# First layer of a two-layer graph network: the sums over a span are shifted by one iteration, with spans of 41, 27, 20 and 13 pairs

**Profiler page.** One profiled execution on the slowest core, in us unless ns is written; L12 is line 12 of the kernel. 1 busy time (PEld: TensorE's weight loads), 2 busy tenths in 40 slices (PEclk: granted clock), 3 DMA queues, 4 the chain that ended last, 5 costly groups with the idle time before them and its releaser, 6 DMA issues. The chain is left out here.

```text
span 8809.8 us, 184173 instructions
## 1 busy us (share of the span) xinstructions
PE 6506.2 (74%) x46840; PEld 4550.3 (52%) x46840; DVE 5870.1 (67%) x21461; ACT 4881.0 (55%) x20823; POOL 6271.5 (71%) x6493
## 2 busy tenths in 40 slices
PE   3666666667767667757757888888888888888887
PEld 2333333334444344434445666666666666666666
DVE  6444444466666676657765777777777777777777
ACT  3666666656666566645503555555555555555555
POOL 3777777767777677767703777777777777777776
PEclk6666666667676677767758888888888888888888
DMA  4333333345555555555462222222222222222222
GB/s 153 106 110 103 105 110 104 104 136 147 156 144 154 154 156 146 143 144 137 125 146 59 44 42 44 43 43 43 43 43 43 43 43 43 43 43 43 43 43 47
DMA packets 998337, 798.56 MB, mean 91 GB/s; under 512 B 620649, under 2 KB 897370, under 8 KB 993414
## 3 DMA queue, kind: packets, MB, share of 16 engines
q1 hardware_dynamic: 583808, 508.28, 22.6%
q0 software_dynamic: 209152, 149.21, 7.6%
q10 hardware_dynamic: 205306, 140.17, 5.2%
HBM read 463.72 MB, written 335.39 MB: 91 GB/s over the span
## 5 line engine op out<-in xcount | busy, mean ns | idle before, releaser
L1169 POOL DMA_INDIRECT hs<-h_tab,idx_sb x3232 | 3065.4, 948 | 1314.0 <-issue 931.3
L866 POOL DMA_INDIRECT binned<-load_b,where x3232 | 3175.2, 982 | 1112.2 <-issue 968.8
L1213 PE MATMUL paths_ps<-w_sb,hid_sb 65*128 65x256 f32 x6472 | 1789.9, 425 | 591.5 <-DVE parts L1303 577.9
L1223 PE MATMUL acc_ps<-parts,onehot 128*128 128x248 f32 x6464 | 1794.6, 430 | 70.6 <-DVE parts L1303 70.4
L1213 PEld LDWEIGHTS paths_ps<-w_sb,hid_sb 65*128 65x128 f32 x6472 | 1314.6, 210 | 997.8 <-DVE parts L1303 797.9
L1184 ACT ACTIVATE scaled<-hs,sh_sb 128x32 f32<-128x32 f32 x3232 | 773.6, 310 | 1815.7 <-DMA hs<-h_tab,idx_sb 1775.2
L1223 PEld LDWEIGHTS acc_ps<-parts,onehot 128*128 128x128 f32 x6464 | 1440.9, 224 | 318.7 <-DVE parts L1303 96.9
L621 PEld LDWEIGHTS rank_ps<-in_bin,ones_b 128*128 128x128 bf16 x2424 | 239.1, 115 | 1788.4 <-DVE in_bin L820 1257.5
L621 PE MATMUL rank_ps<-in_bin,ones_b 128*128 128x294 bf16 (+2 forms) x2424 | 449.6, 309 | 920.6 <-DVE in_bin L820 920.0
L1286 DVE TENSOR_TENSOR prod<-paths_ps,scaled 128x256 f32<-128x256 f32 x2424 | 877.7, 418 | 321.5 <-ACT scaled L1184 321.4
L1191 ACT ACTIVATE dist<-iota_row,delta 128x128 f32<-128x128 f32 x3232 | 1020.1, 386 | 0.0
(11 more groups left out here) (181 smaller groups left out, 9085.3 us busy)
## 6 DMA issues: line engine op xcount, KB each, us to landing
hid_sb<-hidden SPq DMA_DIRECT2D x406, 256.0 KB
dig_sb<-digits SPq DMA_DIRECT2D x202, 512.0 KB
hidden<-hid ACTq DMA_DIRECT2D x202, 512.0 KB
feed<-binned SPq DMA_DIRECT2D x98, 800.0 KB, 5.9
binned<-load_b,where POOLq DMA_INDIRECT x3232
hs<-h_tab,idx_sb POOLq DMA_INDIRECT x3232, 2.3
binned<-zeros SPq DMA_DIRECT2D x40, 850.0 KB
binned<-zeros SPq DMA_DIRECT2D x28, 1050.0 KB
```

Of the source, the lines that this page charges most:

```text
L866: pool.indirect_dma_start(binned, bass.IndirectOffsetOnAxis(ap=where[:, c, t:t + 1], axis=0), load_b[:, c, t, :], None).then_inc(sent[c], 16)
L1169: pool.indirect_dma_start(hs[:, s, t, :], None, h2_tab, bass.IndirectOffsetOnAxis(ap=idx_sb[:, s, t:t + 1], axis=0)).then_inc(got[c], 16)
L1213: last = nc.tensor.matmul(paths_ps[:, c % 2, t, :], hid_sb[:, s, e:e + P], w3_sb[:], start=True, stop=True)
L1223: last = nc.tensor.matmul(acc_ps[:, s, 0:RC], onehot[:, c % 2, t, :], parts[:, c % 2, t, :], start=(q == 0 and t == 0), stop=(q == CH - 1 ...
```

**Old kernel.**

- time before, median of 3 runs: 8820.76 us (8814.54 to 8830.23)
- the profiled execution: its own time, its span: 8811.6 us, 8809.8 us
- busy share of the span: PE, DVE, ACT, POOL: 74%, 67%, 55%, 71%
- first and last scatter of `layer0` (L866): 163.3 us, 4407.1 us
- sums of the last span in `fold` (L941): 4421.8 us to 4579.2 us
- DMA over the span: 798.56 MB, 91 GB/s

**Computes.**

```python
src = jnp.concatenate([_s, _d, _loop])      # 412,500 edges
dst = jnp.concatenate([_d, _s, _loop])
_o = jnp.argsort(dst, stable=True)
src = src[_o]
dst = dst[_o]
...
def _L0_gnn_ref(u, weights, edge_index):
    row, col = (edge_index[0], edge_index[1])
    diff = u[col] - u[row]
    weighted_diff = weights[:, None] * diff
    laplacian = jax.ops.segment_sum(weighted_diff, row, num_segments=u.shape[0])
    return laplacian
...
edge_index = jnp.stack([src, dst])
h = jnp.maximum(_layernorm(x, axis=-1), 0.0)
x = x + _L0_gnn_ref(h, edge_weight, edge_index)
h = jnp.maximum(_layernorm(x, axis=-1), 0.0)
x = x + _L1_gnn_ref(h, edge_index, edge_attr_4, edge_attr_8, 12500, ...)
```

**Patch.** The spans become 41, 27, 20 and 13 pairs. The loop over spans becomes one over seven segments: the whole first span, and for each later span a segment of its first iteration alone and one of the rest. The first iteration of span k sums the last share of span k-2 (none in the second span); the iterations after it sum span k-1, whose own last share falls to the first iteration of span k+1. In the last span the 12 iterations after the first sum all of the third span (`folds` is 27, 20 and 12), still in 2, 2 and 3 blocks for each chunk, and nothing of the third span is left over. The last span's blocks are 204 instead of 208; `USED` is 1,244 of 1,280 rows of `sums_tab`, and the 36 rows that nothing fills are zeroed in the block `prepare`. The early load of `sums_a` is issued after the first iteration of the third and of the fourth span, and holds 4 groups of 128 instead of 5, so `sums_b` holds 6 instead of 5. The hunks of ScalarE, VectorE and GpSimd that repeat the same edit of the loops are cut.

```diff
--- before.py
+++ after.py
@@ -21,7 +21,7 @@
 CLEAR_Q = 44
 SENT0 = 16 * SLOTS // HALF_ROWS // BC
 LB = 8
-SHARES = (0.395, 0.275, 0.21)
+SHARES = (0.405, 0.265, 0.2)
 LAST = 4
 LO = 12
 HR = 64
@@ -70,13 +70,22 @@
     n_of = spans_of(G2)
     Q = len(n_of)
     start_of = [sum(n_of[:k]) for k in range(Q)]
-    each = [-(-(n_of[k] * 2 * GE // SLOTS + RM) // (n_of[k + 1] * BC)) for k in range(Q - 1)]
-    ch_of = [n_of[k + 1] * BC * each[k] for k in range(Q - 1)]
+    folds = [n_of[k + 1] - (k + 2 == Q) for k in range(Q - 1)]
+    each = [-(-(n_of[k] * 2 * GE // SLOTS + RM) // (folds[k] * BC)) for k in range(Q - 1)]
+    ch_of = [folds[k] * BC * each[k] for k in range(Q - 1)]
     least = sum(ch_of) + n_of[-1] * 2 * GE // SLOTS + RM
     NCH = -(-least // P) * P
     KT = NCH // P
-    ch_of.append(NCH - sum(ch_of))
+    ch_of.append(-(-(least - sum(ch_of)) // LAST) * LAST)
+    USED = sum(ch_of)
     first_ch = [sum(ch_of[:k]) for k in range(Q)]
+    segments = [(0, 0, n_of[0], None, 0, 0)]
+    folded_to = 0
+    for k in range(1, Q):
+        segments.append((k, 0, 1, k - 2 if k >= 2 else None, folded_to, n_of[k - 1] - 1))
+        folded_to += k >= 2
+        segments.append((k, 1, n_of[k] - 1, k - 1, folded_to, 0))
+        folded_to += n_of[k] - 1
     KA = (first_ch[1] // P, first_ch[2] // P - 1)
     TRASH = NCH + 16
     pieces = []
@@ -319,7 +328,10 @@
                 for tab in (h2_tab, agg_tab):
                     act.dma_start(tab[NP * C:NT, :].rearrange("(p c) f -> p (c f)", p=4),
                                   zeros[0:4, 0:TAIL // 4 * F]).then_inc(act_out, 16)
-                act.wait_ge(act_out, 16 * 3)
+                if USED < NCH:
+                    act.dma_start(sums_tab[USED:NCH, :].rearrange("k f -> (k f)").rearrange("(p c) -> p c", p=P),
+                                  zeros[:, 0:(NCH - USED) * FW]).then_inc(act_out, 16)
+                act.wait_ge(act_out, 16 * (3 + (USED < NCH)))
 
             @block.tensor
             def _(pe):
@@ -567,13 +579,13 @@
                     sp.dma_start(binned[bass.ds(first + j * (P * q), P * q), :].rearrange("(p q) f -> p (q f)", q=q),
                                  zeros[:].bitcast(bf16)[:, 0:q * PW]).then_inc(blank, 16)
 
-                for k in range(Q):
-                    first_i = sp.snap(R * start_of[k])
-                    fold_i = sp.snap(R * (start_of[k] - n_of[0]))
-                    with sp.Fori(0, R) as r, sp.Fori(0, n_of[k]) as j:
-                        i = first_i + r * n_of[k] + j
+                for k, at_j, n_j, f, at_f, in_f in segments:
+                    first_i = sp.snap(R * (start_of[k] + at_j))
+                    fold_i = sp.snap(R * at_f)
+                    with sp.Fori(0, R) as r, sp.Fori(0, n_j) as j:
+                        i = first_i + r * n_j + j
                         for s in range(2):
-                            g = (j + start_of[k]) * 2 + s
+                            g = (j + (start_of[k] + at_j)) * 2 + s
 
                             sp.wait_ge(msg_ready, (i * 2 + s - 1) * CH + AHEAD)
                             sp.wait_ge(where_ready, (i * 2 + s - 1) * CH + AHEAD)
@@ -589,25 +601,25 @@
                             base = sp.value_load(base_i[:, bass.ds(at, 1)], min_val=0, max_val=NT - P)
                             sp.dma_start(win_sb[:, s, :, :].rearrange("p k f -> p (k f)"), h1_tab[bass.ds(base, P), :]).then_inc(l0_in[s], 16)
 
-                            if k:
+                            if f is not None:
                                 if s == 0:
                                     for c in range(BC):
-                                        sp.wait_ge(sent[c], R * (start_of[k] * 16 * CT) + SENT0)
+                                        sp.wait_ge(sent[c], R * (start_of[f + 1] * 16 * CT) + SENT0)
                                         sp.sem_inc(passed, 1)
-                                    sp.wait_ge(blank, blanks_before(R, k))
+                                    sp.wait_ge(blank, blanks_before(R, f + 1))
                                     sp.sem_inc(passed, 1)
-                                n = each[k - 1] * HALF_B
-                                fi = fold_i + r * n_of[k] + j
+                                n = each[f] * HALF_B
+                                fi = fold_i + r * n_j + j
                                 sp.wait_ge(summed, (fi * 2 + s - 1) * HALF_B + 2 + HALF_B)
                                 sp.sem_inc(passed, 1)
-                                row = (j * 2 + s) * (n * SLOTS) + first_ch[k - 1] * SLOTS
+                                row = ((j + in_f) * 2 + s) * (n * SLOTS) + first_ch[f] * SLOTS
                                 sp.dma_start(feed[:, s, 0:n].rearrange("p k s f -> p k (s f)"),
                                              binned[bass.ds(row, n * SLOTS), :].rearrange("(k p s) f -> p k (s f)", p=P, s=SK)).then_inc(feed_in[s], 16)
                             if s == 0:
                                 if k == 0:
-                                    clear_rows(used * SLOTS, (ch_of[0] - n_of[0] * 2 * GE // SLOTS) * SLOTS, j)
+                                    clear_rows(used * SLOTS, (ch_of[0] - n_of[0] * 2 * GE // SLOTS) * SLOTS, j + at_j)
                                 if k + 1 < Q:
-                                    clear_rows(first_ch[k + 1] * SLOTS, ch_of[k + 1] * SLOTS, j)
+                                    clear_rows(first_ch[k + 1] * SLOTS, ch_of[k + 1] * SLOTS, j + at_j)
 
             @block.tensor
             def _(pe):
@@ -630,14 +642,15 @@
                                          start=False, stop=False, skip_group_check=True)
                     nc.tensor.matmul(ranks, rest_b[:], in_bin[:, c % 2], start=False, stop=False, skip_group_check=True)
 
-                for k in range(Q):
-                    for t in range(CT):
-                        nc.tensor.matmul(ranks[:, t, :], ident[:], base_slot[:, k, :], start=(t == 0), stop=False, skip_group_check=True)
-                    first_i = pe.snap(R * start_of[k])
-                    fold_i = pe.snap(R * (start_of[k] - n_of[0]))
-                    with pe.Fori(0, R) as r, pe.Fori(0, n_of[k]) as j:
-                        i = first_i + r * n_of[k] + j
-                        fi = fold_i + r * n_of[k] + j
+                for k, at_j, n_j, f, at_f, in_f in segments:
+                    if at_j == 0:
+                        for t in range(CT):
+                            nc.tensor.matmul(ranks[:, t, :], ident[:], base_slot[:, k, :], start=(t == 0), stop=False, skip_group_check=True)
+                    first_i = pe.snap(R * (start_of[k] + at_j))
+                    fold_i = pe.snap(R * at_f)
+                    with pe.Fori(0, R) as r, pe.Fori(0, n_j) as j:
+                        i = first_i + r * n_j + j
+                        fi = fold_i + r * n_j + j
                         for c in range(BC):
                             s, q = divmod(c, CH)
                             if q == 0:
@@ -662,8 +675,8 @@
                                     last = nc.tensor.matmul(picks[:, t, :], pick[:, c % 2, t, :], win_sb[:, s, a, :],
                                                             start=(a == 0), stop=(a == PARTS - 1))
                             last.then_inc(picked, 1)
-                            if k:
-                                m = each[k - 1]
+                            if f is not None:
+                                m = each[f]
                                 pe.wait_ge(low_ready, fi * BC + c + 1)
                                 pe.wait_ge(sums_ready, fi * BC + c + 1)
                                 for x in range(m):
...
@@ -738,27 +751,27 @@
                             if c:
                                 middle(c - 1)
 
-                            if k:
-                                m = each[k - 1]
+                            if f is not None:
+                                m = each[f]
                                 act.wait_ge(sums_out[c % 4], (fi * 2 + c // 4) * 16 + 16)
                                 act.wait_ge(summed, fi * BC + c + 1 + 2 + HALF_B)
                                 nc.scalar.activation(sums_sb[:, c % 4, 0:m, :].rearrange("p k f -> p (k f)"), sums_ps[:, c % 2, 0:m * FW],
                                                      ACT.Copy).then_inc(sums_ready, 1)
                                 act.wait_ge(sums_ready, fi * BC + c + 1 + 2)
-                                act.dma_start(sums_tab[bass.ds((j * BC + c) * m + first_ch[k - 1], m), :].rearrange("k (p f) -> p k f", f=FW),
+                                act.dma_start(sums_tab[bass.ds(((j + in_f) * BC + c) * m + first_ch[f], m), :].rearrange("k (p f) -> p k f", f=FW),
                                               sums_sb[:, c % 4, 0:m, :]).then_inc(sums_out[c % 4], 16)
                         middle(BC - 1)
-                    if k in (1, 2):
-                        a, z = ((0, KA[0]), (KA[0], KA[1]))[k - 1]
```

(36 more changed lines are left out.)

**Outcome.** Change in run time: -0.95%.

| | before | after |
|---|---|---|
| median | 8818.10 us (8814.54 to 8830.23, 4 runs) | 8733.71 us (8731.03 to 8739.04, 4 runs) |
| ratio of the runs | | 0.9905, 95% interval 0.9893 to 0.9916 |
| span of the profiled execution | 8809.8 us | 8732.8 us |

The kernel became 84 us faster, 77.0 us by the two profiled spans: the profiled execution before took 8811.6 us, 6.5 us under the median of its runs, and the one after 0.9 us more than its median. The whole of the gain lies in the first layer.

What follows compares the result with a forecast made beforehand. The prediction took GpSimd's scatters to bound the first layer throughout, and summed 8820.8 - 59 (three gaps closed) - 3 (shorter last sums) + 4 (added costs) = 8763 us, with a range of 8745 to 8788 us.

Steps and rivals of the forecast that it cites:

- The three gaps at the span changes: First layer, three span changes: GpSimd runs dry about 20 us at each; summing older blocks closes all three, about 59 us.
- The backlog carries the late feed: Second iteration of a span: SyncE's queue may wait a little, but GpSimd's some 40 us of scatters outlast a late feed.
- GpSimd bounds the first layer throughout: First layer: scatters of 0.96 us, next 0.30 us later with nothing to wait for, 40.4 us for an iteration's 32.
- The small terms: Last sums 51 blocks for 52, 3 us less; larger late load, zeroing, ScalarE's wait, three loop entries, 4 us more.

**Why the prediction named the gain rightly and sized it too small.**

**The three gaps at the span changes: right.** The prediction said that GpSimd ran dry for about 20 us at each of three span changes, because the first iteration of a span waited for everything scattered so far, and that summing older blocks in that iteration would close them, 59 us. They were 19.71, 19.77 and 20.84 us, and after the change the scatters follow each other at 0.30 to 0.31 us across all three changes. That the wait is the cause was shown by putting it back alone, everything else as changed: at the second span it brought a gap of 22.38 us, at the fourth one of 24.94 us, and at all three places gaps of 22.30, 25.14 and 24.08 us, with which the whole gain was gone (ratio to the kernel before 1.0019, interval 1.0009 to 1.0028).

**The backlog carries the late feed: right.** The prediction let SyncE's queue wait a little ahead of the second iteration's feed (the read of the blocks to be summed), since GpSimd would have some 40 us of scatters in hand. The queue of SyncE still waited 7.1 us there, and VectorE stood 1.2 us for it instead of 41.1 us. GpSimd did not notice.

**GpSimd bounds the first layer throughout: wrong, and this is the step that failed.** The prediction said that throughout the first layer each scatter follows the one before with nothing to wait for, save at the span changes; so it put the idle time within the last span at nothing. The last span sums three blocks for each chunk, and there VectorE, TensorE and ScalarE together needed 43 to 44 us for an iteration, against 41 us of GpSimd's 32 scatters (0.985 us in the mean and 0.30 us to the next). Before the change most iterations of that span left GpSimd idle for 1.5 to 3.8 us, ten gaps worth 24.7 us, and nine of the ten end 0.80 us after the instruction of VectorE that completes the messages. It could be read ahead of time: in 400 us of the last span before, GpSimd did 296 scatters, 1.35 us each, where it did 309 in 400 us of the third span, one in 1.29 us. (The 1.26 us and 40.4 us for an iteration that the prediction used hold for the usual scatter of 0.96 us; with the mean of 0.982 us it is 1.29 us and 41.2 us.) The rows:

```profile
3100.00:3500.00 400.00, 286.90 (x3680) 173.35 (x3678) 278.63 (x1305) 255.72 (x1353) 305.98 (x309) 0.71 0.55 147
4000.00:4400.00 400.00, 283.98 (x4174) 181.55 (x4174) 301.31 (x1479) 235.99 (x1232) 291.13 (x296) 0.71 0.50 136
```

(the columns are the stretch, its length, the busy time and count of PE, its weight loads, DVE, ACT and POOL, then the clock, the DMA share and GB/s). The same view after, in the last span:

```profile
3900.00:4300.00 400.00, 294.72 (x4336) 188.27 (x4332) 312.68 (x1540) 243.96 (x1274) 306.34 (x308) 0.72 0.51 138
```

308 scatters now, one in 1.30 us, with the same three blocks for each chunk.

**Why those gaps went too.** The drain cost twice. It made one gap of 20 us, and it threw away the backlog of scatters with which GpSimd could have bridged slower iterations. The lag of GpSimd's first scatter of an iteration behind VectorE's first instruction of it, in us, for the iterations of the last span in order:

```
before                        54 18 18 18 17 18 17 17 18 17 17 18
after                         35 35 34 33 32 31 29 27 27 25 24 22 20
wait back at the last span    16 20 19 19 19 19 18 17 18 18 18 18 19
```

(the 54 holds VectorE's stand for the feed). Before, GpSimd ran dry at the span change and never got ahead again, as its partners were the slower side. After, it enters the span with 35 us and spends 15 us over 13 iterations; the span ends just before the backlog does. With the wait put back at this span alone, the lag is 16 to 20 us all through, twelve small gaps of 28.6 us together come back beside the one of 24.94 us, and the kernel takes 48 us more than the changed one. That is the cause of the part that was missed. Its size is less sure: on that chip the kernel with the wait at the second span alone, which entered the last span with the full lag of 35 us, still had 7.2 us of small gaps at the end, so the lost backlog accounts for at least 21 of the 28.6 us. Leaving out most of the third block's compares and matmuls in the kernel before, with all its transfers kept, left two gaps of over 1 us of the ten and ran at 0.9963 (0.9949 to 0.9977) of the kernel before: it is the work on that block that makes the iterations too slow for GpSimd. The new spans of 41, 27, 20 and 13 pairs without the shift made the kernel 15 us slower, ratio 1.0020 (1.0010 to 1.0029), so they are no part of the gain.

**The small terms: near, with one missing.** The prediction took 3 us off for 51 instead of 52 blocks of last sums. From the last scatter to the end of these sums it was 169.2 us after and 172.3 us before, 3.1 us less. It put 4 us on for a larger late load, zeroing, ScalarE's wait and loop entries together, a figure behind which no row stood. From the end of the sums to the first gather of the second layer it was 160.6 us instead of 158.1 us, and the first scatter of the first layer came 1.4 us later, 3.9 us together; which of the four things makes them was not tried, so the agreement may be luck. What the prediction had not counted is that the scatters themselves took 3182.1 instead of 3175.2 us. Among the other kernels their sum lay between 3176 and 3184 us, the 3184 us in one without the shift, so this is not shown to belong to the change.

**The total.** 59.4 + 24.7 + 0.3 - 6.9 - 1.4 + 0.9 = 77.0 us by the profiled executions, 84 us by the medians. The prediction added up to 58 us and ended its range at 8745 us; the kernel took 8733.71 us, and without the missed 24.7 us it would have taken some 8758 us, inside the range.

On what the 0.96 us of a scatter is: the Trainium skill, Perfetto Trace Analysis, section "DMA Instruction — SWDGE (GPSIMD)", says that the end of such an instruction in the profile is the end of writing the descriptors and not of moving the data. The trace agrees: GpSimd's next scatter starts 0.30 us after the 0.96 us, while a gather of the second layer, 0.948 us long on GpSimd, lands 2.3 us after its issue in the median. It bears on the account in this way: where GpSimd bounds the first layer, its pace is the pace of issuing, 32 x 1.29 = 41.2 us for an iteration, and a drain must wait for the landings on top. At the first span change before, the feed was issued at 1810.31 us, 1.8 us after the last scatter of the span had ended on GpSimd.

**What to carry to other kernels.**

When one engine runs behind a queue of ready work, a point where everything drains costs its own gap and then the loss of the backlog as well, wherever the stages ahead are slower than that engine until the next refill; price both. Read the bottleneck stage by stage, by the rate of the bounding engine's instructions (here 1.35 against 1.29 us), since a sum of small idle times labelled "issue" can hold real gaps once in each iteration. Where the work of a later step depends on the last output of an earlier one, letting it trail by one iteration can remove the drain for little; here gaps of 84.4 us were closed and 77.0 us were gained, and most of the 7 us between them are longer scatters that are not shown to come from the change.

**What the runs showed of the hardware.**

An idle time that the profile labels "issue" was not always the fixed 0.30 us between two scatters. In the last span before it was up to 3.4 us, once in 44 us. Each such gap ahead of an iteration's first scatter ended 0.80 us after VectorE's `load_b` instruction, as the large gaps do (0.80 to 0.81 us) that the profile does put down to VectorE, and the gaps came back with the wait and went away with most of the third block's work. So they were waits for VectorE that the profile did not attribute. One gap of 1.68 us is not explained by this.

A mean scatter on GpSimd took 982 to 985 ns in all kernels though the median was 958 ns (962 ns in one of them), with single ones up to 1,587 ns; what lengthens those was not tried.
